# Last-three-stage norms: variance as rows turned in 32x32 blocks, reciprocal roots spread by a DRAM round trip

### Which function is being tuned?

```python
def _layernorm(x, axis=-1, eps=1e-05):
    m = jnp.mean(x, axis=axis, keepdims=True)
    v = jnp.var(x, axis=axis, keepdims=True)
    return (x - m) / jnp.sqrt(v + eps)
...
x = L0_attn_x                                   # (4, 1024, 128) f32
x = _layernorm(x + _L0_attn_ref(x, ...))        # stage 0: decayed linear attention
x = _layernorm(x + _L0_ffn_ref(x, ...))         # stage 1: 32 routed experts and a shared one
x = _layernorm(x + _L1_attn_ref(x, ...))        # stage 2: causal linear attention, 16 heads
x = _layernorm(x + _L1_ffn_ref(x, ...))         # stage 3: 16 routed experts and a shared one
```

### Which lines change?

It applies to the tails of stages 1, 2 and 3, except the last group of stages 2 and 3: 22 of the 32 tails. The variance of chunk c is written as 32 equal rows at partitions 32c to 32c+31 of `T`, 128 tokens wide. VectorE transposes this 128x128 tile in blocks of 32x32, so that every 32nd column holds the variances; epsilon and the power work on these four columns; a second block transpose turns the result back to rows. Of these, four rows are stored to DRAM (2 KB), and one transfer reads them back as 512 values for each of 128 partitions (256 KB, into `sq`). The multiplication reads that tile and not PSUM. The `spread` matmuls of these tails are gone. The multiplication `xo` stands later in the order; in stage 2 the routing steps move back with it.

```diff
 TAIL1_END = (("h1", 0), ("d0", 1), ("h2", 1), ("d1", 2), ("d2", 4), ("r", 6), ("sq", 6), ("var", 9), ("ve", 9),
-             ("pow", 9), ("bc", 13), ("xo", 13))
+             ("pow", 9), ("rt", 12), ("xo", 23))
@@ TAIL2_AT
-    ("pow", ("num", 1, 1)), ("bc", ("num", 1, 3)), ("xo", ("num", 1, 3)),
-    ("logit", ("kv", 3, 0)), ("sig", ("kv", 3, 1)), (0, ("kT", 3, 0)), (1, ("num", 2, 0)), (2, ("num", 2, 1)),
-    (3, ("num", 2, 2)), (4, ("num", 2, 3)), (5, ("den", 2, 0)), (6, ("U", 2, 0)), (7, ("U", 2, 1)),
-    (8, ("num", 3, 1)), ("cwT", ("num", 3, 3)), ("cw", ("den", 3, 0)),
+    ("pow", ("num", 1, 1)), ("rt", ("num", 1, 3)), ("xo", ("kT", 3, 1)),
+    ("logit", ("num", 2, 1)), ("sig", ("num", 2, 1)), (0, ("num", 2, 2)), (1, ("num", 2, 3)), (2, ("den", 2, 0)),
+    (3, ("U", 2, 0)), (4, ("U", 2, 1)), (5, ("num", 3, 0)), (6, ("num", 3, 1)), (7, ("num", 3, 2)),
+    (8, ("num", 3, 3)), ("cwT", ("U", 3, 0)), ("cw", ("U", 3, 1)),
@@ TAIL (stages 1 and 3)
-     ("var", 2), ("ve", 0), ("pow", 1.5), ("bc", 6), ("xo", 0)),
+     ("var", 2), ("ve", 0), ("pow", 1.5), ("rt", 4), ("xo", 22)),
-    (("h1", 0), ("d0", 2), ("h2", 2), ("d1", 1.5), ("d2", 2.5), ("r", 2), ("sq", 3),
-     ("var", 3.5), ("ve", 0.5), ("pow", 0), ("bc", 6), ("xo", 0)),
+    (("h1", 0), ("d0", 2), ("h2", 2), ("d1", 1.5), ("d2", 2.5), ("r", 2), ("sq", 2.5),
+     ("var", 3), ("ve", 0.5), ("pow", 0), ("rt", 2.5), ("bc", 0), ("xo", 15.5)),
@@
+def turned(stage, g):
+    return stage > 0 and not (stage >= 2 and g == NG - 1)
@@ sync engine, tail
+                if k == "rt" and turned(stage, g):
+                    sp.wait_ge(t_rt, turned_before(stage, g) + 1)
+                    sp.wait_ge(t_xo, tails(stage, g))
+                    sp.dma_start(rstd_list[:, :], rstd_rows[0:P:32, :])                      .then_inc(d_list, 16)
+                    sp.wait_ge(d_list, 16 * (turned_before(stage, g) + 1))
+                    sp.dma_start(rstd_wide[:, :], rstd_list[:, :].rearrange("c t -> (c t)")[None, :].to_broadcast([P, GROUP]))                      .then_inc(d_rows, 16)
@@ TensorE, tail
-                    variance(t_var)
-                elif k == "bc":
+                    if turned(stage, g):
+                        for c in range(NC):
+                            last = pe.matmul(T[32 * c:32 * c + 32, 0:CH], mean_w[:, 0:32], sq[:, c * CH:(c + 1) * CH],
+                                             start=True, stop=True)
+                        last.then_inc(t_var, 1)
+                    else:
+                        variance(t_var)
+                elif k == "bc" and not turned(stage, g):
@@ VectorE, tail
-                    dve.tensor_scalar(var[:, :], T[:, 0:NC], 1e-5, None, ALU.add).then_inc(t_ve, 1)
+                    if turned(stage, g):
+                        dve.transpose(var_turned[:, :], T[:, 0:CH]).then_inc(t_vt, 1)
+                        dve.wait_ge(t_vt, turned_before(stage, g) + 1)
+                        dve.tensor_scalar(var_col, var_col, 1e-5, None, ALU.add).then_inc(t_ve, 1)
+                    else:
+                        dve.tensor_scalar(var[:, :], T[:, 0:NC], 1e-5, None, ALU.add).then_inc(t_ve, 1)
+                elif k == "rt" and turned(stage, g):
+                    if turned_before(stage, g) == 0:
+                        dve.wait_ge(init_turned, 1)
+                    dve.wait_ge(t_rs, n + 1)
+                    dve.transpose(rstd_rows[:, :], rstd_turned[:, :]).then_inc(t_rt, 1)
                 elif k == "xo":
-                    dve.wait_ge(t_bc, n + 1)
-                    dve.tensor_tensor(XT[:, cols(g)], r[:, :], T[:, :], ALU.mult).then_inc(t_xo, 1)
+                    if turned(stage, g):
+                        dve.wait_ge(d_rows, 16 * (turned_before(stage, g) + 1))
+                        spread_rstd = rstd_wide
+                    else:
+                        dve.wait_ge(t_bc, spread_before(stage, g) + 1)
+                        spread_rstd = T
+                    dve.tensor_tensor(XT[:, cols(g)], r[:, :], spread_rstd[:, :], ALU.mult).then_inc(t_xo, 1)
@@ GpSimd, tail
-                    pool.tensor_tensor(rstd[:, :], var[:, :], minus_half[:, :], ALU.pow).then_inc(t_rs, 1)
+                    if turned(stage, g):
+                        pool.tensor_tensor(rstd_col, var_col, minus_half[:, :], ALU.pow).then_inc(t_rs, 1)
+                    else:
+                        pool.tensor_tensor(rstd[:, :], var[:, :], minus_half[:, :], ALU.pow).then_inc(t_rs, 1)
```

More of the change, by code:

```diff
@@ L304, with turned_before, spread_before @@
 ROUTE_OPS = ((2, 3, 3, 1, 1, 1, 3, 3, 4), (4, 3, 3, 3, 2, 1, 3, 3, 4))
+def turned(stage, g):
+    return stage > 0 and not (stage >= 2 and g == NG - 1)
+def turned_before(stage, g):
+    return NG * (stage - 1) + g - (stage == 3)
+def spread_before(stage, g):
+    return g if stage == 0 else NG + (stage == 3)
 def following(stage, g):
@@ L518, in build @@
         var = sb("var", [P, NC])
+        var_turned, rstd_turned = sb("var_turned", [P, CH]), sb("rstd_turned", [P, CH])
+        rstd_rows = var_turned
+        var_col = var_turned[:, :].rearrange("p (q j) -> p q j", j=32)[:, :, 0]
+        rstd_col = rstd_turned[:, :].rearrange("p (q j) -> p q j", j=32)[:, :, 0]
+        rstd_wide = sq
+        rstd_list = nc.dram_tensor("rstd_list", (NC, CH), F32)
         rstd = sb("rstd", [P, NC])
@@ L598, in build @@
         d_den = [sem(f"c_denominator_rows_stored{b}") for b in range(2)]
+        d_list, d_rows = sem("rstd_rows_stored"), sem("rstd_rows_spread")
+        t_vt, t_rt = sem("t_var_turned"), sem("t_rstd_turned")
+        init_turned = sem("rstd_turned_zeroed")
         d_rb = [sem(f"c_denominator_rows_spread{b}") for b in range(2)]
@@ L1720, in tail @@
                     wait_apart(pool, t_ve, n + 1, passed_pool)
-                    pool.tensor_tensor(rstd[:, :], var[:, :], minus_half[:, :], ALU.pow).then_inc(t_rs, 1)
+                    if turned(stage, g):
+                        pool.tensor_tensor(rstd_col, var_col, minus_half[:, :], ALU.pow).then_inc(t_rs, 1)
+                    else:
+                        pool.tensor_tensor(rstd[:, :], var[:, :], minus_half[:, :], ALU.pow).then_inc(t_rs, 1)
             pool.memset(rbias[1][:, :], PAD).then_inc(init_pool, 1)
             pool.memset(minus_half[:, :], -0.5).then_inc(init_half, 1)
+            pool.memset(rstd_turned[:, :], 0.0).then_inc(init_turned, 1)
             pool.wait_ge(init_half, 1)
+            pool.wait_ge(init_turned, 1)
             schedule(pool, main, tail)
```

### What does the profiler show before the change?

The page is one execution under the profiler, slowest core; times in us unless marked ns, Lnnn a source line. Parts: engine busy times, 40 slices in busy tenths (PEclk is TensorE's granted clock), DMA queues, the critical chain, the costliest instruction groups (busy, mean ns, idle before and its releaser), DMA issues.

```text
span 1406.9 us, 28336 instructions
## 1 busy us (share of the span) xinstructions
PE 1313.0 (93%) x11314; PEld 945.9 (67%) x11314; DVE 861.0 (61%) x2073; ACT 628.7 (45%) x1140; POOL 382.7 (27%) x350
## 2 busy tenths in 40 slices
PE   6988898789999999999999999999999996899997
PEld 4656666567777777767766666666666674577775
DVE  4677777687655655555447575747475747555553
ACT  4433334254554555465435353535353433344443
POOL 1111211165565555640000000000000000356564
PEclk9999999899999999999999999999999998999999
DMA  7000000100000000000211010111020111000000
GB/s 254 2 1 1 1 2 1 46 1 2 0 1 0 1 0 1 1 1 25 74 43 47 23 48 23 44 27 45 25 46 25 39 36 46 1 8 16 8 16 15
DMA packets 27802, 35.05 MB, mean 25 GB/s; under 512 B 4016, under 2 KB 25528, under 8 KB 26936
## 3 DMA queue, kind: packets, MB, share of 16 engines
q1 hardware_dynamic: 27672, 33.25, 8.4%
HBM read 29.05 MB, written 4.19 MB: 24 GB/s over the span
## 4 chain that ended last, share of the span: by engine, by line
PE 73%; DVE 13%; issue 7%; ACT 3%; POOL 3%; DMA 1%; DVEq 0%; POOLq 0%; SPq 0%; ACTq 0%
PE bank L715 12%; PE bank L717 11%; PE bank L716 11%; PE bank L917 4%; PE bank L1015 4%; PE bank L764 4%; PE bank L895 4%; PE bank L908 3%; PE bank L975 3%; PE bank L848 3%; PE bank L936 2%; PE bank L969 2%; PE bank L881 2%; PE bank L929 2%; DVE top L1507 1%
## 5 line engine op out<-in xcount | busy, mean ns | idle before, releaser
L1387 DVE TENSOR_TENSOR ft<-fs,bank 128x512 f32<-128x512 f32 x192 | 132.1, 688 | 185.2 <-PE bank L717 183.3
L1155 ACT ACTIVATE fs<-bank 128x512 f32<-128x512 f32 x208 | 124.4, 598 | 265.9 <-PE bank L717 265.9
L1618 POOL TENSOR_TENSOR h_lo<-y_or_h,h_hi 128x512 fp32r<-128x512 f32 x144 | 185.6, 1291 | 195.6 <-ACT h_hi L1077 195.2
L717 PE MATMUL bank<-x_hi_r,w_lo 128*128 128x512 f32 x480 | 189.9, 396 | 0.0
L1180 ACT ACTIVATE fs<-bank 128x512 f32<-128x512 f32 x128 | 76.7, 599 | 174.8 <-PE bank L717 174.7
L1425 DVE TENSOR_TENSOR probs<-bank,cst 128x512 f32<-128x512 f32 x128 | 82.2, 685 | 70.7 <-PE bank L895 70.4
L1300 DVE TENSOR_TENSOR probs<-bank,cst 128x512 f32<-128x512 f32 x128 | 85.1, 687 | 63.9 <-PE bank L764 62.7
L1612 POOL TENSOR_TENSOR x_lo<-XT,x_hi_r 128x512 fp32r<-128x512 f32 x24 | 30.8, 1285 | 339.2 <-ACT x_hi_r L1067 339.2
L717 PEld LDWEIGHTS bank<-x_hi_r,w_lo 128*128 128x128 f32 x480 | 90.5, 189 | 21.5
L1618 POOL TENSOR_TENSOR h_lo<-probs,h_hi 128x512 fp32r<-128x512 f32 x64 | 82.9, 1295 | 76.9 <-ACT h_hi L1077 76.8
L715 PE MATMUL bank<-x_hi_r,w_hi 128*128 128x512 f32 x208 | 92.3, 444 | 3.6 <-DVE probs L1387 2.6
(11 more groups left out here) (233 smaller groups left out, 2969.8 us busy)
## 6 DMA issues: line engine op xcount, KB each, us to landing
arena<-den_rows SPq DMA_DIRECT2D x32, 256.0 KB, 5.3
w_ffn<-den_rows SPq DMA_DIRECT2D x32, 256.0 KB, 5.5
w_ffn<-in_w SPq DMA_DIRECT2D x1, 3264.0 KB, 20.9
den_rows<-rden SPq DMA_DIRECT2D x32, 64.0 KB, 1.5
out<-XT SPq DMA_DIRECT2D x8, 256.0 KB, 2.1
XT<-in_x SPq DMA_DIRECT2D x1, 1792.0 KB, 9.0
w_ffn<-in_w SPq DMA_DIRECT2D x1, 1728.0 KB, 12.9
arena<-in_w SPq DMA_DIRECT2D x1, 1536.0 KB, 6.6
```

Of the source, the lines that this page charges most:

```text
L717: return pe.matmul(out_, w_rest, x, start=False, stop=stop)
L1155: act.activation(fs[:, s % 2, :], bank[s % 2][:, :], ACT.Silu).then_inc(f_s[i], 1)
L1387: dve.tensor_tensor(dst, fs[:, s % 2, :], bank[2 + s % 2][:, :], ALU.mult).then_inc(f_t[i], 1)
L1618: pool.tensor_tensor(h_lo[:, s % 3, :], fh[s % 3], h_hi[:, s % 3, :].bitcast(F32), ALU.subtract).then_inc(f_hl[i], 1)
```

### What were the times without the change?

| | |
|---|---|
| time, median of 3 | 1408.26 us (1406.56 to 1414.17) |
| the profiled execution | 1408.64 us, span 1406.9 us |
| busy: TensorE, VectorE, ScalarE, GpSimd | 1313.0, 861.0, 628.7, 382.7 us |
| chain that ended last | PE 73%, DVE 13%, issue 7%, ACT 3%, POOL 3%, DMA 1% |
| 310 to 700 us (stage 1 for the most part), PE busy | 382.87 of 390 us |
| 700 to 1120 us (stage 2), PE busy | 407.58 of 420 us |
| 1120 to 1400 us (stage 3 for the most part), PE busy | 257.39 of 280 us |
| GpSimd power, 128x4, x32 | 1089 ns mean |
| 64 KB store of denominators, x32 | 1.5 us from issue to landing |
| 256 KB spread of denominators | 5.3 and 5.5 us from issue to landing |

### What was predicted before the run?

TensorE was taken to bound all three changed stages. Savings of 20 us (spread), 2 (waits) and 14 (variance), less 7 charged for stage 2's round trip, gave 29 us less: 1379 us, range 1367 to 1394.

### Faster or slower?

Change in run time: -1.4%.

| | before | after |
|---|---|---|
| time, median | 1409.63 us | 1390.17 us |
| span of the profiled execution | 1406.9 us | 1388.2 us |
| busy: TensorE / VectorE | 1313.0 / 861.0 us | 1283.8 / 877.0 us |

The ratio is 0.9863, 95% interval 0.9832 to 0.9894: 19.5 us less, 1.4% faster. The forecast was 1379 us, 29 us less, with a range of 1367 to 1394.

A forecast was written before the change was run, and what follows sets the result against it.

The forecast's parts named there:

- The bound and the work removed: Stages 1 to 3: TensorE bounds all three, so what leaves its queue in 22 tails comes off the time.
- The spread: In each of 22 tails, removing the matmuls that spread the reciprocal roots saves 0.91 us of TensorE, 20 us in all.
- the wait for GpSimd ahead of them: TensorE's wait of 0.29 us before the spread goes too; such waits are worth about 2 us in all.
- The variance: In each of 22 tails, four overlapping strips take about 0.22 us instead of 0.88, saving 0.65 us, 14 us in all.
- the failed step: Stage 2: store and spread barely fit ahead of the denominators, charged 1 us a group; no charge for the steps' new order.
- What was charged for the round trip: Stage 2: store and spread through DRAM take 1.5 and 5.5 us, some 7 us; charged 1 us for each of 7 groups.
- the forecast's terms: Per tail: 0.91 us for the spread, 0.29 us for the wait before it, 0.65 us for the variance.
- The strongest way to a slower kernel: Stage 2: round trip holds denominators, masking and TensorE 5 us a group, strips run singly; about 1423 us, slower at 0.04.

### Why the forecast of 1379 us held only in its range

**The bound and the work removed: right.** The forecast said that TensorE bounds the last three stages and that what leaves it comes off the time. Where nothing else was disturbed it did: with the norm changed in stages 1 and 3 alone, the kernel took 1385.8 us against 1410.7 of the kernel before, measured beside it. A group went from 41.01 to 39.80 us in stage 1 and from 23.48 to 21.37 us in stage 3.

**The spread: right in kind, too low in stages 2 and 3.** The forecast put the matmuls that spread the roots at 0.91 us a tail, by one tail of stage 3, and the wait for GpSimd ahead of them at 0.29 us in that stage. In stage 1 the eight records hold TensorE from 424.86 to 425.68, 0.82 us, with no wait in steady groups; in stage 2 from 800.61 to 801.70, 1.09 us. In stage 3 the gap ahead of them counts too. Timeline of TensorE, the kernel before and then the kernel after at the same place:

```profile
1266.34 0.39 PE L848 MATMUL bank<-CW,sel 96*128 96x512 bf16 x1
1267.03 1.16 PE L975 MATMUL bank<-cst,rstd 128*128 128x128 f32 x8 [0.29 <-POOL rstd L1721]
1267.94 0.48 PE L715 MATMUL bank<-h_hi,w_hi 128*128 128x512 f32 x1
...
1259.83 0.39 PE L878 MATMUL bank<-CW,sel 96*128 96x512 bf16 x1
1259.87 0.58 PE L745 MATMUL bank<-h_hi,w_hi 128*128 128x512 f32 x1
```

From the matmul ahead of the spread to the one behind it were 1.60 us and are now 0.04: 1.56 us saved, not 1.20.

**The variance: the right mechanism, too much saved in stages 1 and 3.** The forecast let four products, each on its own strip of 32 partitions, run together in 0.22 us, as the denominators' matmuls do. They do run together, but cost more. Timeline of TensorE after the change, stage 1:

```profile
419.16 0.40 PE L747 MATMUL bank<-x_hi_r,w_lo 128*128 128x512 f32 x1
419.48 0.43 PE L1058 MATMUL bank<-sq,cst 128*32 128x128 f32 x8
419.84 0.50 PE L745 MATMUL bank<-x_hi_r,w_hi_first 128*128 128x512 f32 x1
```

It starts 0.32 us behind the matmul before it, where matmuls of that kind follow each other in 0.23, and holds TensorE for 0.36 us: 0.45 in all. The old form took 0.80 us in stage 1 (420.02 to 420.82) and 0.94 in stage 3, so 0.35 and 0.49 us a tail were saved and not 0.65. In stage 2, where the matmuls beside it are partial ones in both kernels (64*128 and 64*64 in their records), it went from 0.98 to 0.35 us: 0.63 us saved, close to the forecast. That is about 11 us over 22 tails and not 14. The forecast's row came from the middle of a run of strip matmuls; in stages 1 and 3 a set of four stands alone between full-width ones. The Trainium skill, TensorEngine Tiling (Array Packing), section Key Properties, says that changing the tiling mode drains TensorE; the extra 0.09 us ahead of the first of them and the first matmul's late start behind them agree with it, and so does the larger saving in stage 2, though no run here isolates it.

**Stage 2: the failed step, and the main cause of the missing gain.** The forecast charged 1 us a group there, for the round trip through DRAM on the denominators' queue, against 1.56 us saved, and put the new order of the tail's steps at nothing without a reason. The group grew by 0.89 us instead, and two of six by more, 8.3 us over six groups. It was not the round trip. With the new order of the stage 2 tail alone, on the old norm and with no added transfer, a group takes 73.1 to 73.4 us against 70.47, and the kernel 1432.7 us against 1410.7 measured beside it: the order costs 2.7 to 3.0 us a group. The change moves the norm's multiplication back by half a chunk, to give the transfers time, and presses the nine routing steps behind it into a shorter stretch. TensorE then waits 1.44 us for the last of them before it transposes the routing weights, and 0.95 us for the denominators' sum, which VectorE reads behind another routing step. Together, 2.4 us a group, they outweigh the 1.7 us that the norm saves there. With those transposes put one unit later and nothing else changed, a group takes 69.90 us and the kernel 1384.2: one of the two waits gone, 1.46 us a group back, with the round trip still in place.

**What was charged for the round trip: too much.** The spread of 256 KB lands 3.1 us after issue (5.5 was taken from the denominators' transfers of the same size). VectorE does wait longer with it: between 740 and 1120 us its division waits for the denominators for 4.7 us in all, where it waits 2.6 in the kernel before and 1.3 in the kernel with the new order alone. But no wait of TensorE follows from it. With the order alone a group takes 73.12 us and with the full change 71.36, 1.76 less, and the work that left TensorE held it for 1.72 us.

**What made up for it, in part by luck.** In stage 3 the group shrank by 2.11 us, more than the 1.85 us that the forecast's terms make there, mostly by the gap ahead of the spread. Another gain was not foreseen at all. In the kernel before TensorE stands still for 2.19 us near the start of stage 2, and the granted clock from 708 to 712 us is 0.61:

```profile
707.29 0.64 PE L929 MATMUL bank<-probs,v 128*4 128x128 f32 x12 [2.19 <-issue]
```

The kernel with the order alone has this too (3.29 us); the four kernels with the new norm in stage 1 do not. It is worth about 4 us, and what ends it is shown by no run. The difference of 18.7 us between the two profiled spans adds up as follows: 8.6 us less over seven group lengths of stage 1, 5.2 less between stages 1 and 2 with this stall in it, 8.3 more over six lengths of stage 2, 12.7 less over six of stage 3, and 0.5 less in all the rest.

**The strongest way to a slower kernel** named in the forecast was the denominators' queue; that delay did not reach TensorE. The real danger stood in the same stage but in VectorE's program order: 2.7 to 3.0 us a group, of which the norm's saving covers 1.7.

### What carries over to other kernels?

When a change moves a step later in program order, price what moves with it: here the lines of the diff that only rename places cost more in stage 2 than the new transfers. For each step moved, look for the consumer on the bounding engine that stands next behind it, and for the other work in the producer's queue between them. Putting that consumer one unit later gave back 1.46 us a group here; moving routing steps out of the way of the other wait gave nothing, as they then held the next consumer for 0.79 us. Where whole times scatter by some microseconds, the distance between the same instruction in two neighbouring groups, at a granted clock of 1.00, tells a difference of tenths of a microsecond: behind stage 0, which is the same in all six kernels, the first variance of stage 1 started anywhere from 338.0 to 344.6 us.

### What did the runs show of the hardware?

The same multiplication takes longer when it reads both inputs from SBUF while GpSimd works. In the steady groups of stages 1 and 3 it takes 1.08 us where the old form, with one input in PSUM, took 0.68; in stage 2, where GpSimd is nearly idle, the new form takes 0.68 too. VectorE and GpSimd after the change, in stage 1 (two timelines):

```profile
356.39 1.08 DVE L1643 TENSOR_TENSOR XT<-r,sq 128x512 f32<-128x512 f32 x1
```

```profile
355.62 1.29 POOL L1669 TENSOR_TENSOR h_lo<-probs,h_hi 128x512 fp32r<-128x512 f32 x1 [1.02 <-ACT h_hi L1113]
```

GpSimd's subtraction ends at 356.91, 0.52 us into the multiplication, and the multiplication is 0.40 us longer. The Trainium skill, SBUF — State Buffer, section Who interferes with whom, says that a VectorE instruction with two SBUF inputs contends with a GpSimd instruction that reads SBUF; the trace agrees. TensorE shows no wait for it; it takes 14 x 0.4 us of VectorE's idle time.

The granted clock fell behind the longest wait of the new order, which adds to its price. The kernel after, windows ahead of and behind TensorE's wait of 2.20 us at 1098.97 (start:end, length, engines' busy time, clock, DMA):

```profile
1094.00:1098.00 4.00, 2.65 (x30) 1.52 (x22) 3.83 (x12) 2.17 (x4) 0.00 (x0) 1.00 0.00 0
1098.90:1105.00 6.10, 5.38 (x28) 3.81 (x29) 5.36 (x23) 1.95 (x4) 0.00 (x0) 0.57 0.17 42
```

A clock of 0.57 is a stretch at 1.2 GHz for the most part. The wait of 2.2 us in that group and a fall behind it stand also in the kernel with the order alone and in the one with the transposes later; in the kernel before the wait there is 1.17 us and the clock stays at 1.00. Behind the waits of 0.95 and 1.22 us of the steady groups, with TensorE busy in between, the clock fell in one of five groups of the kernel after, so the traces give no sharp rule. Falls come also in stage 0, which no experiment touched, and may be why the whole times lie further apart than the groups explain; that was not isolated.
